# Edge stage of a graph-attention layer: two of a round's eight stops added on VectorE instead of TensorE

## What was changed

Stops 3 and 7 of a round are no longer carried by TensorE. Their second product ends the accumulation and raises `summed`; VectorE then reads the PSUM bank, multiplies the stop before by `keep` (0 or 1), adds, and writes `acc`, in place of ScalarE's copy. `keep` is loaded to all 128 partitions for this, where it was on one. VectorE adds stop 3 behind `differences`, and stop 7 one round later, between the first weighting and the first scoring. The product for the tops moves ahead of the products of stop 3 on TensorE.

```diff
-        keep = s.sb("keep", [1, L.stops])
+        keep = s.sb("keep", [P, L.stops])
...
-            sp.dma_start(keep[:, :], T[L.name + "_keep"].rearrange("(a s) -> a s", a=1)).then_inc(loaded, 16)
+            sp.dma_start(keep[:, :], T[L.name + "_keep"].partition_broadcast(P)).then_inc(loaded, 16)
...
 # ScalarE, round_
-                if two_behind:
-                    collect(p - 2, RS - 1)
...
-                collect_of(3)
                 collect_of(4)
...
 # VectorE
+            def add(p, n):
+                g = p * RS + n
+                dve.wait_ge(added, g)
+                dve.wait_ge(summed, g + 1)
+                dve.scalar_tensor_tensor(acc[:, n % AS, :], acc[:, (n - 1) % AS, :], keep[:, bass.ds(g, 1)], pa[:, n % 2, 0:WV], ALU.mult, ALU.add
+                                         ).then_inc(added, 1)
...
                 weigh_of(0)
+                if two_behind:
+                    add(p - 2, RS - 1)
                 score_of(0)
...
                 if now_:
                     differences(p)
+                if behind:
+                    add(p - 1, 3)
                 score_of(2)
                 score_of(3)
...
 # TensorE, sum_of_stop
+                whole = n % 4 == 3
                 for u in range(2):
                     v = 2 * (n - 2 * b) + u
-                    pe.matmul(pa[:, n % 2, 0:WV], hot[:, b, v, :], got[:, k, v, D:ROW], start=(u == 0), stop=False)
+                    mm = pe.matmul(pa[:, n % 2, 0:WV], hot[:, b, v, :], got[:, k, v, D:ROW], start=(u == 0), stop=(whole and u == 1))
+                if whole:
+                    mm.then_inc(summed, 1)
...
 # TensorE, round_
                 carry_of(2)
-                sum_of(3)
                 if now_:
                     spread_tops(p)
+                sum_of(3)
                 expand_of(3)
-                carry_of(3)
                 sum_of(4)
...
                 sum_of(7)
-                carry_of(7)
```

More of the change, by code:

```diff
@@ L1414, in make_hot, with round_ @@
                 act.activation(hot[:, b, :, :], apart[:, b % 2, :, :], ACT.Relu, scale=-1.0, bias=K["ones"][:, 0:1]).then_inc(hot_ready, 1)
-            def round_(p, at, two_ahead, ahead, now_, behind, two_behind):
+            def round_(p, at, two_ahead, ahead, now_, behind):
                 def collect_of(n):
@@ L1464, in _ @@
             act.wait_ge(set_up, 2)
-            round_(0, 0, True, True, True, False, False)
-            round_(1, 1, True, True, True, True, False)
+            round_(0, 0, True, True, True, False)
+            round_(1, 1, True, True, True, True)
             with act.Fori(0, TIMES) as i:
                 for c in range(LOOP):
[L1469 to L1473, removed]
+                    round_(LOOP * i + 2 + c, 2 + c, True, True, True, True)
+            round_(ROUNDS - 2, ROUNDS - 2, False, True, True, True)
+            round_(ROUNDS - 1, ROUNDS - 1, False, False, True, True)
+            round_(ROUNDS, ROUNDS, False, False, False, True)
         @block.vector
@@ L1564, in weigh, with round_ @@
                 dve.tensor_tensor(rows, rows, w.unsqueeze(3).broadcast_to((P, U, H, V)), ALU.mult).then_inc(rhs_ready, 1)
-            def round_(p, at, turn, ahead, now_, behind):
+            def add(p, n):
[4 more added lines that the diff above has]
+                                         ).then_inc(added, 1)
+            def round_(p, at, turn, ahead, now_, behind, two_behind):
                 def weigh_of(b):
@@ L1597, in _ @@
             done = link.here
-            round_(0, 0, 0, True, True, False)
+            round_(0, 0, 0, True, True, False, False)
             done = link.here - done
-            round_(1, 1, 0, True, True, True)
+            round_(1, 1, 0, True, True, True, False)
             with dve.Fori(0, TIMES) as i:
@@ L1603, in _ @@
                 for c in range(LOOP):
-                    round_(LOOP * i + 2 + c, 2 + c, i, True, True, True)
+                    round_(LOOP * i + 2 + c, 2 + c, i, True, True, True, True)
             link.leave(TIMES)
-            round_(ROUNDS - 2, ROUNDS - 2, 0, True, True, True)
-            round_(ROUNDS - 1, ROUNDS - 1, 0, False, True, True)
-            round_(ROUNDS, ROUNDS, 0, False, False, True)
+            round_(ROUNDS - 2, ROUNDS - 2, 0, True, True, True, True)
+            round_(ROUNDS - 1, ROUNDS - 1, 0, False, True, True, True)
+            round_(ROUNDS, ROUNDS, 0, False, False, True, True)
+            round_(ROUNDS + 1, ROUNDS + 1, 0, False, False, False, True)
         @block.tensor
```

## What the kernel has to compute

```python
e = jnp.einsum('ehd,ehd->eh', q[src], k[dst]) * scale
m = jax.ops.segment_max(e, dst, num_segments=n)
ex = jnp.exp(e - m[dst])
denom = jax.ops.segment_sum(ex, dst, num_segments=n)
sa = ex / denom[dst]
agg = jax.ops.segment_sum(sa[:, :, None] * v[src], dst, num_segments=n)
```

## The kernel as it stood

| | |
|---|---|
| time, median of 3 runs | 6093.3 us (6092.17 to 6097.96) |
| the profiled execution's own time | 6085.21 us |
| its span in the trace | 6083.3 us |
| TensorE busy, share of the span | 78% |
| VectorE | 62% |
| ScalarE | 46% |
| GpSimd | 51% |

### One profiled run, no edit

The page is one execution under the profiler, slowest core; times in us unless marked ns, Lnnn a source line. Parts: engine busy times, 40 slices in busy tenths (PEclk is TensorE's granted clock), DMA queues, the critical chain, the costliest instruction groups (busy, mean ns, idle before and its releaser), DMA issues. The chain is left out here.

```text
span 6083.3 us, 88211 instructions
## 1 busy us (share of the span) xinstructions
PE 4742.8 (78%) x22381; PEld 3449.3 (57%) x22382; DVE 3787.6 (62%) x9072; ACT 2793.3 (46%) x5885; POOL 3076.9 (51%) x3260
## 2 busy tenths in 40 slices
PE   5987689999999894798895334656556569999999
PEld 4763367777777794565664333444444446656665
DVE  6874388888888674222224976777777765444443
ACT  1541067777777341454442314776776722222222
POOL 1767367777777585777774004777777700000000
PEclk9988899999999655899997567777777779999999
DMA  2004589888998782433231265555555520000000
GB/s 59 1 18 128 185 269 281 280 279 279 281 283 279 192 198 73 115 84 70 68 80 46 68 198 162 150 152 150 150 151 149 151 77 12 12 12 12 12 3 9
DMA packets 587316, 786.99 MB, mean 129 GB/s; under 512 B 207757, under 2 KB 427253, under 8 KB 586679
## 3 DMA queue, kind: packets, MB, share of 16 engines
q0 software_dynamic: 159136, 383.90, 23.0%
q1 hardware_dynamic: 290103, 351.59, 18.3%
q10 hardware_dynamic: 137972, 50.36, 3.4%
HBM read 633.98 MB, written 158.32 MB: 130 GB/s over the span
## 5 line engine op out<-in xcount | busy, mean ns | idle before, releaser
L1378 POOL DMA_INDIRECT b_got<-tmp_l_table,b_src x928 | 881.0, 949 | 361.5 <-issue 237.0
L2512 POOL DMA_INDIRECT w_got<-tmp_l_table,w_src x928 | 882.1, 951 | 284.4 <-issue 277.2
L3255 POOL DMA_INDIRECT t_got<-tmp_f_table,t_src x672 | 634.5, 944 | 220.7 <-issue 202.4
L2775 PE MATMUL w_pa<-w_got,w_hot 128*128 128x264 f32 x1856 | 593.3, 473 | 94.0 <-DVE w_got L2682 91.5
L1628 PE MATMUL b_pk<-b_keys,b_hot_t 128*128 x1856 | 461.8, 392 | 113.0 <-issue 95.6
L3758 ACT ACTIVATE l_h<-l_ph,l_bn 128x896 f32<-128x896 f32 x224 | 245.0, 1096 | 653.1 <-PE l_ph L3805 653.1
L3706 DVE SCALAR_TENSOR_TENSOR l_accs<-l_po,l_prob,l_accs 128x256 f32 (+1 forms) x392 | 173.5, 480 | 564.5 <-PE l_po L3815 564.5
L2775 PEld LDWEIGHTS w_pa<-w_got,w_hot 128*128 128x128 f32 x1856 | 408.6, 232 | 200.9 <-issue 118.0
L1641 PE MATMUL b_pa<-b_got,b_hot 128*128 128x260 f32 x1856 | 482.7, 383 | 0.4 <-issue 0.3
L1628 PEld LDWEIGHTS b_pk<-b_keys,b_hot_t 128*128 128x128 f32 x1856 | 340.5, 193 | 175.1 <-issue 131.9
L3377 PE MATMUL t_po<-t_w,t_hid 128*128 128x256 f32 x1568 | 376.0, 394 | 29.9 <-DVE t_y L3325 16.8
(11 more groups left out here) (582 smaller groups left out, 10499.3 us busy)
## 6 DMA issues: line engine op xcount, KB each, us to landing
tmp_g_acc<-b_sums SPq DMA_DIRECT2D x232, 260.0 KB, 3.5
b_spread<-tmp_g_rel_rows SPq DMA_DIRECT2D x116, 256.0 KB, 6.7
w_spread<-tmp_g_rel_rows SPq DMA_DIRECT2D x116, 256.0 KB, 3.5
e_attr<-in_edge_attr ACTq DMA_DIRECT2D x103, 256.0 KB, 4.4
tmp_f_experts<-t_y SPq DMA_DIRECT2D x28, 896.0 KB, 4.5
t_spread<-tmp_f_rel_rows SPq DMA_DIRECT2D x174, 128.0 KB, 5.0
yl_y<-tmp_f_experts SPq DMA_DIRECT2D x20, 896.0 KB, 11.1
b_got<-tmp_l_table,b_src POOLq DMA_INDIRECT x928, 4.5
```

The lines of the kernel that those rows point to most:

```text
L1378: pool.indirect_dma_start(out=got[:, m % NB, u, :], out_offset=None, in_=T["l0_table"], in_offset=bass.IndirectOffsetOnAxis(ap=src[:, m * ...
L2512: pool.indirect_dma_start(out=got[:, p % 3, u, :], out_offset=None, in_=T["l1_table"], in_offset=bass.IndirectOffsetOnAxis(ap=src[:, p * R ...
L2775: mm = pe.matmul(pa[:, (k * RS + n) % SUMS, 0:WV], hot[:, (k * B4 + b) % 3, u - b * U, :], got[:, k, u, 0:WV], start=(u == 2 * n), stop=(u ...
L3255: pool.indirect_dma_start(out=got[:, g % RING, u, :], out_offset=None, in_=T["f_table"], in_offset=bass.IndirectOffsetOnAxis(ap=src[:, g * ...
```

## On the chip

The kernel needs nearly the same time, 0.49% less.

The changed kernel takes 6066.41 us (median, 6056.78 to 6070.7) against 6093.33 us: a ratio of 0.9951, 95% interval 0.994 to 0.9962, 27 us less. The profiled execution took 6063.72 us, its span is 6061.8 us.

What follows compares the result with a forecast made beforehand. TensorE's order was taken to bound the round: two carries save 1.1 us, stop 7's 0.54 us is given back, about 0.55 us is kept. Over 58 rounds that is 32 us, or 6061 us, between 6035 and 6092.

Steps and rivals of the forecast that it cites:

- TensorE bounds the round and has little slack; a carry holds it 0.54 us: Edge stage of layer 0: TensorE, busy 93.1%, bounds the round; two carries fewer free 1.1 us of a round.
- The round of 21.27 us: Edge stage of layer 0: one round takes 21.27 us, and 58 rounds make 1,234 us of the kernel.
- VectorE's two idles pay for the two additions of 0.86 us together: VectorE's idles ahead of the fade, 0.95 us a round, and for the tops' product, 0.74 us, cover two additions.
- The path over the spread rows gives back the carry of stop 7: ScalarE idles 1.5 us a round for late spread rows, so stop 7's 0.54 us is lost, stop 3's 0.55 us kept.
- its way to a slower kernel: VectorE waits before score 0 for stop 7, delaying stop 4's carry: 0.4 us more per round, 6116 us; slower chance 0.14.

## Review

### Why the prediction was right in its time, and wrong in what took the gain back

The measured 6066.41 us lies 5 us above the forecast 6061 us and inside the range of 6035 to 6092 us. The main cause of the gain is the one forecast: TensorE's order of work has two carries less (products that add an earlier stop's running sum), which held it some 1.1 us a round. Of this 0.52 us a round was kept in the profiled execution (30.1 us of the stage over 58 rounds), 27 us of the whole. That the time came out so near is in part luck: the forecast had 0.54 us a round given back to one limit, and about as much was held back by another.

Two stretches of TensorE's timeline, before and after, show what the carries held. Before:

```profile
1318.62 0.70 PE L1650 MATMUL b_pa<-b_sums,const_ident 128*128 x2 [0.47 <-ACT b_sums L1406]
...
1322.73 1.04 PE L1641 MATMUL b_pa<-b_got,b_hot 128*128 128x260 f32 x4
...
1328.97 1.04 PE L1641 MATMUL b_pa<-b_got,b_hot 128*128 128x260 f32 x4
...
1330.56 0.28 PE L1654 MATMUL b_px<-const_ident,b_one 128*128 128x128 f32 x1
```

After:

```profile
1327.71 0.70 PE L1662 MATMUL b_pa<-b_sums,const_ident 128*128 x2
...
1331.38 1.04 PE L1651 MATMUL b_pa<-b_got,b_hot 128*128 128x260 f32 x4
...
1338.74 1.04 PE L1651 MATMUL b_pa<-b_got,b_hot 128*128 128x260 f32 x4
1339.62 0.27 PE L1666 MATMUL b_px<-const_ident,b_one 128*128 128x128 f32 x1
```

From the carry of stop 2 to the sum of stop 4, the stretch of stop 3's carry, TensorE took 4.11 us before and 3.67 us after, 0.44 us less. From the sum of stop 7 to the transpose of the scores it took 1.59 us and 0.88 us, 0.71 us less, of which 0.54 us is the carry. Together these are 1.15 us a round.

The steps, one by one:

- *TensorE bounds the round and has little slack; a carry holds it 0.54 us.* For stop 3 this held, with 0.44 us for the size: with that stop alone moved to VectorE, a round of the stage became 0.43 us shorter, and the kernel took 6068.42 us. The round of 21.27 us is one round; 58 of them would be 1,234 us, where the stage from first to last sum was 1207.9 us. The forecast's sum does not use it.
- *VectorE's two idles pay for the two additions of 0.86 us together.* Right in the sum: the additions took 484 ns each, 0.97 us a round, and VectorE's idle ahead of the fade (the rescaling of the last stop) and ahead of the tops (maxima that TensorE returns to it) fell from 0.96 and 0.74 us to nothing. A third idle of 0.54 us, ahead of the copy of the chain ends, went too, which the forecast did not count. But a new idle of 0.88 us stands ahead of the addition of stop 7.
- *The path over the spread rows gives back the carry of stop 7.* The spread rows are the edges' places, copied to all partitions by a transfer that is requested behind the store of stops 4 and 5; ScalarE waited 1.5 us a round for them, with the copies of stops 0 and 1 behind that wait, and stop 7's carry is not on that path. This is the step that failed for the changed kernel, though the size was nearly right. There ScalarE's wait for those rows fell from 1.5 to 0.55 us a round, and TensorE waited 0.74 us a round for the addition of stop 3 on VectorE. Requesting the rows earlier took ScalarE's wait away altogether and left the stage where it was, 1178.1 against 1177.8 us.
- *In its place: a loop.* VectorE's addition of stop 7 stands 13.85 us ahead of the end of its addition of stop 3; the carry of stop 4 waits for that one; and TensorE needs the rest of the 20.65 us until VectorE sees stop 7 summed again. Adding stop 3 ahead of the differences (the work of 1.5 us that stands in front of it on VectorE) shortens this loop and took 15.8 us from the stage (6047.08 us); adding stop 7 behind the products of the first scoring took 10.9 us (6053.72 us). The prediction named this mechanism, VectorE standing ahead of its first scoring until stop 7 is summed and the carry of stop 4 coming late, as its way to a slower kernel; it was at work, and cost part of the gain rather than all of it.
- *The spread rows are the next limit, not a wrong idea.* With stop 7 alone moved, where that loop is open, only 0.15 us a round was kept, and TensorE's wait for ScalarE's copies rose from 0.44 to 0.90 us a round; the kernel took 6084.36 us. There the trace shows the rows late by 1.79 us on ScalarE, the copy of stop 0 behind them, and the carry of stop 1 waiting 0.72 us for that copy. With stop 3 added earlier, the earlier request of the rows was worth 19.6 us of the stage; without it, nothing.

So the gain was held back by two limits close behind one another. Kept 0.52, held by the loop 0.27 (15.8 us over 58) and by the spread rows 0.34 us (19.6 over 58) make 1.13 us a round, near the 1.15 us by which the two stretches of TensorE became shorter. The agreement is not a proof: the earlier request was not tried on the kernel before, where it may be worth something by itself. Each addition on VectorE also takes a copy of 0.375 us from ScalarE, and no run separates that from the carry; ScalarE stood idle 120.2 us of 600 for the carries before the change, so its copies were not what filled the round. That the product for the tops was moved was not tried alone either. It stands within the first of the two stretches, which shortened by no more than one carry, so its new place saved TensorE nothing there; and with stop 7 alone moved the product had its new place too, and the stage gained 0.15 us a round in all. In the changed kernel it ends more than 2 us before VectorE reads it (1307.88 against 1310.49 us), so its old place could hardly have cost anything there.

DMA traffic, 288 GB/s from 1000 to 1600 us of the changed kernel, did not set the round: with stop 3 added earlier and the rows requested earlier it rose to 296 GB/s and the kernel became faster. The Trainium skill (Perfetto Trace Analysis, section Roofline) gives 358 GB/s as a core's share of HBM when both cores of a pair use it, and says that a core alone can pull more; both rates here lie under it, and no run shows that limit. The same page (section Optimization Strategies) advises to work on the engines that keep the matmul engine waiting; the trace agrees, with one shade: TensorE waited 0.74 us a round for VectorE, and it took no less work on VectorE to remove that wait, only an earlier place for one instruction of 0.48 us.

### What to carry to other kernels

When work moves from a full engine to one with idle time, write down the closed chain that the move makes between the two (here: addition, carry, sums, addition), add up the work on it, and compare it with the busy time of each engine; the longest of these is the first candidate for what sets the round. An old chain between other engines can stand close behind it, as the one over the spread rows did. Where the added instruction stands in its engine's order then decided as much here as its own length. A wait that vanished in one place and returned elsewhere with nearly the same total (15.8 and 15.0 us) was the mark of such a chain here, and removing a shorter path, as the early request of the spread rows did, showed nothing until the longer one was open.

### What the runs showed of the hardware

An addition of 128x260 values with one operand in PSUM took VectorE 484 ns, but its next instruction began 0.40 us after the addition's start (1332.65 to 1333.05 us), so 0.40 us is what it cost in the stream. ScalarE's copy of the same width took 375 ns. The transfer of the spread rows took 6.7 us (median, issue to landing) before and 5.8 us after the change, although the stage moved more bytes per second (282 and 289 GB/s from 1240 to 1340 us); why they landed sooner was not followed up.
